# Node windows of 64 rows in two partition halves, and a rebuilt prologue, in a graph tensor-product kernel with layer norm

## The diff under test

A window now covers 64 nodes and 64 message rows instead of 128 and 112. Sixteen windows make an oct: eight lie in partitions 0 to 63 and eight in 64 to 127, read by eight transfers of two windows each. The mask has 512 columns instead of 1,024 on all 128 partitions, and the aggregation runs in tiles of 64 rows by 32 columns, the two halves alternating; the number of matmuls stays. A partition holds two neighbouring nodes of x and out, where it held four, so the contiguous pieces of those transfers are 1 KB instead of 2 KB. The stores of out are issued by ScalarE instead of SP. In the prologue the attributes are split in three pieces, the first of 512 columns a row, which feeds slots 0 and 1 without the way through DRAM; scaling is folded into other operations; the histogram gives way to a search: for each window edge a matmul picks the row of 400 destinations that it falls in, and VectorE and ScalarE count the smaller ones. The window offsets are stored before the flag is known, and the order of the prologue's parts on each engine is new.

```diff
-HT = 2
-RN = 4
+WN = 64
+RN = 2
+HT = OT // RN
+RT = 2
 QN = 32
-WE = 112
+WE = 64
+NR = 128
+NP = OT * P // WN // 2
 NO = 98
 LAG = 7
 WINS = 4
@@ -32,12 +36,13 @@
 TERMS = 5
 COEF = 10
 PARTS = 3
+AR = 10
 AP_ROWS, AP_COLS = 100, 5120
 E_ATTR = AP_COLS * AP_ROWS // COEF
-PIECES = (slice(0, 4 * QE), slice(4 * QE, AP_COLS))
+PIECES = (slice(0, QE), slice(QE, 4 * QE), slice(4 * QE, AP_COLS))
 DP, DC = 125, 400
-HCH = 100
-HB = 32
+DK = DP + 1
+NB = 2 * NP + 1
...
+            sp.wait_ge(s_hz, 1)
+            for part in range(PARTS):
+                for t in range(2):
+                    if part < 2:
+                        sp.wait_ge(s_hc, part + 1)
+                    else:
+                        sp.wait_ge(s_hl, 1)
+                    sp.dma_start(ht[part * COEF:(part + 1) * COEF, t * QE:(t + 1) * QE],
+                                 hp[part][t:AP_ROWS:AR, 0:QE]).then_inc(s_ht[0], 16)
             harmonics_sp(sp, 0)
+            harmonics_in(sp, 2)
...
+        def harmonics_in(sp, t):
+            k, r, first = t // AR, t % AR, t % WINS
+            need(sp, s_coef, 5 * (t - 3) + 5 if t >= WINS else 0)
+            sp.wait_ge(s_hw, 16 * PARTS * (1 if k < 1 else 2 if k < 4 else 3))
+            sp.dma_start(ht[0:PARTS * COEF, first * QE:(first + 2) * QE].rearrange("j (t c) -> j t c", t=2),
+                         harm_d.rearrange("(j r) c -> j r c", r=AR)[:, r:r + 2,
+                                                                    k * QE:(k + 1) * QE]).then_inc(s_ht[first // 2], 16)
...
+        def high_act(act, i):
+            act.wait_ge(s_cst, 16)
+            act.wait_ge(s_ha[i], 16)
+            nc.scalar.activation(hp[0][:, PIECES[i]], ha[:, PIECES[i]], ACT.Identity, scale=a_scale).then_inc(s_hc, 1)
+        def middle_act(act, i):
+            act.wait_ge(s_hr, i + 1)
+            nc.scalar.copy(hp[1][:, PIECES[i]], ha[:, PIECES[i]]).then_inc(s_hc, 1)
+        def rest_dve(dve, i):
+            dve.wait_ge(s_cst, 16)
+            dve.wait_ge(s_hc, 2 * i + 1)
+            nc.vector.scalar_tensor_tensor(ha[:, PIECES[i]], ha[:, PIECES[i]], a_scale, hp[0][:, PIECES[i]], ALU.mult,
+                                           ALU.subtract).then_inc(s_hr, 1)
+        def low_dve(dve, i):
+            dve.wait_ge(s_hc, 2 * i + 2)
+            nc.vector.tensor_tensor(hp[2][:, PIECES[i]], ha[:, PIECES[i]], hp[1][:, PIECES[i]],
+                                    ALU.subtract).then_inc(s_hl, 1)
+        def row_ps(odd):
+            return agg_ps[0:NO, 0:OT // 2, :] if odd else agg_ps[0:NO, OT // 2:OT, :]
+        def rows_pe(pe, pairs):
+            for i in pairs:
+                for odd in (True, False):
+                    if odd and i == NP:
+                        continue
+                    if odd:
+                        need(pe, s_cv, i)
+                    else:
+                        need(pe, s_ca, i)
+                    pe.wait_ge(s_sel, 1)
+                    pe.wait_ge(s_iota, 1)
+                    nc.tensor.matmul(row_ps(odd).rearrange("p j f -> p (j f)")[:, 0:DC + 1],
+                                     sel[0:DK, i if odd else NP + i, :], dhf[0:DK, :], start=True,
+                                     stop=True).then_inc(s_gr, 1)
+        def count_dve(dve, pairs):
             v = nc.vector
-            need(dve, s_hist, ch - 1)
-            for d in range(2):
-                last = v.tensor_tensor(
-                    oh[:, ch % 2, d, :, :], iota_b[:, :, :],
-                    qb[:, d, ch * HCH:(ch + 1) * HCH].unsqueeze(1).to_broadcast([DP, HB, HCH]), ALU.is_equal)
-            last.then_inc(s_oh, 1)
+            dve.wait_ge(s_iota, 2)
+            for i in pairs:
+                dve.wait_ge(s_gr, 2 * i + 1)
+                rows = row_ps(True).rearrange("p j f -> p (j f)")
+                v.tensor_scalar(less[0:NO, :], rows[:, 0:DC], cut[0:NO, i:i + 1], 0.0, ALU.is_lt, ALU.add,
+                                accum_out=inrow[0:NO, i:i + 1])
+                v.tensor_copy(full[0:NO, i:i + 1], rows[:, DC:DC + 1]).then_inc(s_cv, 1)
+        def count_act(act, pairs):
+            act.wait_ge(s_iota, 2)
+            for i in pairs:
+                act.wait_ge(s_gr, 2 * i + 2 if i < NP else 2 * NP + 1)
+                rows, c = row_ps(False).rearrange("p j f -> p (j f)"), NP + i
+                nc.scalar.activation(sign[0:NO, :], rows[:, 0:DC], ACT.Sign, bias=cut[0:NO, c:c + 1], scale=-1.0,
+                                     accum_out=inrow[0:NO, c:c + 1])
+                nc.scalar.copy(full[0:NO, c:c + 1], rows[:, DC:DC + 1]).then_inc(s_ca, 1)
...
+            v.tensor_scalar(upto[0:DK, :, :], edges[0:DK, :, :], dhf[0:DK, DC - 1:DC], None, ALU.is_le).then_inc(s_q, 1)
+            low_dve(dve, 0)
             dve.wait_ge(s_q, 2)
-            def scale(i):
-                v.tensor_scalar(ha[:, PIECES[i]], ha[:, PIECES[i]], a_scale, None, ALU.mult).then_inc(s_hs, 1)
-            def rest(i):
-                dve.wait_ge(s_hc, 2 * i + 1)
-                v.tensor_tensor(ha[:, PIECES[i]], ha[:, PIECES[i]], hp[0][:, PIECES[i]], ALU.subtract).then_inc(s_hr, 1)
-            def third(i):
-                dve.wait_ge(s_hc, 2 * i + 2)
-                v.tensor_tensor(hp[2][:, PIECES[i]], ha[:, PIECES[i]], hp[1][:, PIECES[i]],
-                                ALU.subtract).then_inc(s_hl, 1)
-            one_hots(dve, 0)
-            dve.wait_ge(s_cst, 16)
-            dve.wait_ge(s_ha, 32)
-            scale(0)
-            one_hots(dve, 1)
-            rest(0)
-            scale(1)
-            dve.wait_ge(s_tab, 64)
-            v.tensor_copy(dstf_tab[:, :], dst_tab[:, :]).then_inc(s_dstf, 1)
+            v.scalar_tensor_tensor(sel[0:DK, :, :], edges[0:DK, :, :], prev[0:DK, 0:1], upto[0:DK, :, :], ALU.is_gt,
+                                   ALU.mult).then_inc(s_sel, 1)
...
+            v.tensor_tensor(lo_f[0:NO, 0:NP], inrow[0:NO, 0:NP], full[0:NO, 0:NP], ALU.add)
+            v.scalar_tensor_tensor(lo_f[0:NO, NP:NB], inrow[0:NO, NP:NB], 0.5, full[0:NO, NP:NB], ALU.mult,
+                                   ALU.add).then_inc(s_lo, 1)
...
-        def histogram_pe(pe, chunks):
-            for ch in chunks:
-                pe.wait_ge(s_oh, ch + 1)
-                for c in range(HCH):
-                    last = nc.tensor.matmul(pro_ps[0:HB, 0:HB], oh[:, ch % 2, 0, :, c], oh[:, ch % 2, 1, :, c],
-                                            start=(ch == 0 and c == 0), stop=(ch == DC // HCH - 1 and c == HCH - 1))
-                last.then_inc(s_hist, 1)
...
             pe.wait_ge(s_mask, o + 1)
-            for j in range(OT):
-                h, col = j // RN, j % RN * QN
-                if j == PE_TILES:
-                    need(pe, s_yv, o)
-                for c in range(RN):
-                    last = nc.tensor.matmul(
-                        agg_ps[c * QN:(c + 1) * QN, j, :], mask[0:WE, ho, h * RN + c, col:col + QN],
-                        win[0:WE, w, h * RN + c, 0:P], start=(j >= PE_TILES),
-                        stop=(j == PE_TILES - 1 or j >= PE_TILES), tile_position=(0, c * QN))
-                if j % RN == RN - 1:
-                    last.then_inc(s_agg, 1)
+            for jj in range(OT // RT):
+                for b in range(RT):
+                    j = b * (OT // RT) + jj
+                    h, r = j // RN, j % RN
+                    if j == PE_TILES:
+                        need(pe, s_yv, o)
+                    for c in range(4):
+                        k = (h * 4 + c) % OT
+                        last = nc.tensor.matmul(
+                            agg_ps[c * QN:(c + 1) * QN, j, :],
+                            mask[b * WN:b * WN + NR // RT, ho, k, r * QN:(r + 1) * QN],
+                            win[b * WN:b * WN + NR // RT, w, k, 0:P], start=(j >= PE_TILES), stop=True,
+                            skip_group_check=(j < PE_TILES), tile_position=(b * WN if RT > 1 else 0, c * QN))
+                    if j % (OT // 2) == OT // 2 - 1:
+                        last.then_inc(s_agg, 1)
...
-                v.tensor_tensor(mask[0:WE, hn, :, :], iota_f[0:WE, :].unsqueeze(1).to_broadcast([WE, OT, P]),
-                                dloc[0:WE, hn, :].unsqueeze(2).to_broadcast([WE, OT, P]),
+                if RT > 1:
+                    dve.wait_ge(s_iof, 1)
+                else:
+                    dve.wait_ge(s_iota, 3)
+                v.tensor_tensor(mask[0:NR, hn, :, :], iota_f[0:NR, :].unsqueeze(1).to_broadcast([NR, OT, WN]),
+                                dloc[0:NR, hn, :].unsqueeze(2).to_broadcast([NR, OT, WN]),
                                 ALU.is_equal).then_inc(s_mask, 1)
...
+            if nodes and exists(at, s - LAG - 3, NO):
+                y3 = (o - 3) % WINS
+                act.wait_ge(s_norm, o - 2)
+                oct_io(act, (o - 3) * OT * P, o - 3 == NO - 1, out, False, on[:, y3, :, :], s_out[y3])
...
-                for i in range(OT // 2):
-                    sp.dma_start(win[0:WE, w, 2 * i:2 * i + 2, :],
```

(178 more changed lines are left out.)

141 lines of the change are left out of this document (65 added, 76 removed).

## What the kernel has to compute

```python
def _layernorm(x, axis=-1, eps=1e-05):
    m = jnp.mean(x, axis=axis, keepdims=True)
    v = jnp.var(x, axis=axis, keepdims=True)
    return (x - m) / jnp.sqrt(v + eps)
...
                seg = jnp.einsum('uvw,ijk,eui,evj->ewk', weights[k], _W3J[k], x1s, x2s, optimize='optimal') * _NORM[k]
                out = out.at[:, e:f].add(seg.reshape(E, mo * (2 * lo + 1)))
...
        i, j = (edge_index[0], edge_index[1])
        summand = _tensor_product(x[i], edge_attr, [w0, w1, w2, w3, w4])
        out = jax.ops.segment_sum(summand, j, num_segments=x.shape[0])
        return out / float(np.sqrt(NUM_NEIGHBORS))
    edge_index = jnp.stack([src, dst])
    x = _layernorm(x + _L0_gnn_ref(x, edge_index, edge_attr_9, L0_gnn_w0, L0_gnn_w1, L0_gnn_w2, L0_gnn_w3, L0_gnn_w4), axis=-1)
    return x
```

## Where the time went without the edit

| what | value |
|---|---|
| median time (lowest, highest) of 3 runs | 803.45 us (799.27, 803.82) |
| the profiled execution: its own time, its span | 796.28 us, 794.5 us |
| PE, DVE, ACT, POOL busy | 88%, 90%, 69%, 58% of the span |
| DMA share and rate from 300 to 400 us | 0.96, 288 GB/s |
| queue q1 (loads of x, windows and attributes, stores of out) | 151,879 packets, 156.89 MB, 66.1% of 16 engines |
| queue q0 (gathers) | 12,544 packets, 25.72 MB, 12.9% |
| queue q10 (stores of messages) | 14,112 packets, 25.90 MB, 9.0% |
| windows read per slot | 4 transfers of 112.9 KB |
| x read, out written per slot | 512.0 KB each |

### One profiled run, no edit

One profiled execution on the slowest core, in us unless ns is written; L12 is line 12 of the kernel. 1 busy time (PEld: TensorE's weight loads), 2 busy tenths in 40 slices (PEclk: granted clock), 3 DMA queues, 4 the chain that ended last, 5 costly groups with the idle time before them and its releaser, 6 DMA issues.

```text
span 794.5 us, 26828 instructions
## 1 busy us (share of the span) xinstructions
PE 700.5 (88%) x9520; PEld 419.1 (53%) x9520; DVE 712.2 (90%) x2111; ACT 551.6 (69%) x1378; POOL 457.1 (58%) x500
## 2 busy tenths in 40 slices
PE   3378899999999999999999999999999999999962
PEld 3363355555555555555555555555555555555541
DVE  4667689999999999999999999999999999999985
ACT  0312357777777777777777877777777777787787
POOL 2887587655666665666575665665565657652000
PEclk9999999999999999999999999999999999999998
DMA  7242799999999999999899999999999999999894
GB/s 151 76 136 68 203 255 255 298 299 263 295 309 286 271 303 293 288 281 321 263 310 290 275 301 300 276 304 270 302 298 272 322 267 297 290 290 282 261 311 155
DMA packets 178676, 210.29 MB, mean 265 GB/s; under 512 B 19073, under 2 KB 107518, under 8 KB 178435
## 3 DMA queue, kind: packets, MB, share of 16 engines
q1 hardware_dynamic: 151879, 156.89, 66.1%
q0 software_dynamic: 12544, 25.72, 12.9%
q10 hardware_dynamic: 14112, 25.90, 9.0%
HBM read 128.20 MB, written 80.23 MB: 262 GB/s over the span
## 4 chain that ended last, share of the span: by engine, by line
PE 67%; DVE 14%; issue 9%; DMA 5%; ACT 3%; SPq 1%; POOL 0%; POOLq 0%; DVEq 0%; ACTq 0%
PE agg_ps L518 24%; PE mt_ps L554 12%; PE agg_ps L531 10%; PE c_ps L505 9%; DVE prod L633 8%; PE mt_ps L557 7%; PE m_ps L544 5%; DVE both L578 2%; DMA dst_tab<-dst_tail 2%; ACT on L610 2%; PE agg_ps L431 2%; DMA xn<-x 1%; DVE dif L579 1%; SPq L757 1%; DMA msg_scratch<-mrow 1%
## 5 line engine op out<-in xcount | busy, mean ns | idle before, releaser
L469 POOL DMA_INDIRECT xg<-x,src_tab x392 | 431.1, 1100 | 150.3 <-issue 131.4
L610 ACT ACTIVATE on<-ha_y,nmr,rstd 128x128 f32<-128x128 f32 x784 | 322.2, 484 | 105.5 <-DVE nmr L600 105.4
L633 DVE TENSOR_TENSOR prod<-xts,c_ps 128x512 f32<-128x512 f32 x490 | 327.1, 673 | 50.1 <-PE c_ps L505 48.7
L518 PEld LDWEIGHTS agg_ps<-win,mask 112*32 112x32 f32 x6272 | 215.3, 109 | 98.2 <-issue 88.2
L518 PE MATMUL agg_ps<-win,mask 112*32 112x128 f32 x6272 | 245.9, 274 | 0.0
L505 PE MATMUL c_ps<-ht,gsel_sb 128*128 128x512 bf16 x490 | 166.2, 390 | 36.4 <-DVE prod L633 36.3
L570 DVE BATCH_NORM_STATS2 st<-ha_y 128x6 f32<-128x128 f32 x784 | 160.4, 276 | 0.1
L672 DVE TENSOR_TENSOR mask<-iota_f,dloc 112x1024 f32<-112x1024 f32 x98 | 119.3, 1218 | 0.0
L482 POOL TENSOR_TENSOR dloc<-win,node_base 112x8 f32<-112x8 f32 x98 | 21.5, 219 | 164.3 <-DMA win<-msg_scratch 133.7
L531 PE MATMUL agg_ps<-xn,cst_sb 128*128 128x512 f32 x196 | 101.5, 599 | 10.5 <-DMA xn<-x 5.6
L554 PE MATMUL mt_ps<-prod,w_sb 128*32 128x512 f32 x784 | 104.8, 607 | 0.0
(11 more groups left out here) (68 smaller groups left out, 343.9 us busy)
## 6 DMA issues: line engine op xcount, KB each, us to landing
xn<-x SPq DMA_DIRECT2D x97, 512.0 KB
out<-on SPq DMA_DIRECT2D x97, 512.0 KB
win<-msg_scratch SPq DMA_DIRECT2D x392, 112.9 KB
msg_scratch<-mrow ACTq DMA_DIRECT2D x98, 258.0 KB
xg<-x,src_tab POOLq DMA_INDIRECT x392
ht<-harm_scratch SPq DMA_DIRECT2D x49, 60.0 KB
ha_y<-attrT SPq DMA_DIRECT2D x1, 1800.0 KB
harm_scratch<-hp SPq DMA_DIRECT2D x3, 600.0 KB
```

The costliest lines, as they stand in the source:

```text
L469: pool.indirect_dma_start(out=xg[:, b, t, :], out_offset=None, in_=x[:, :], in_offset=bass.IndirectOffsetOnAxis(ap=src_tab[:, c:c + 1], ax ...
L518: last = nc.tensor.matmul(agg_ps[c * QN:(c + 1) * QN, j, :], mask[0:WE, ho, h * RN + c, col:col + QN], win[0:WE, w, h * RN + c, 0:P], star ...
L610: last = nc.scalar.activation(ot[:, j, :], yt[:, j, :], ACT.Identity, bias=nmr[:, sl, j:j + 1], scale=rstd[:, sl, j:j + 1])
L633: v.tensor_tensor(prod[:, h, c, :], xts[:, h, :], c_ps[c % 3][:, :], ALU.mult).then_inc(s_prod, 1)
```

## A guess before measuring

The prediction took the TensorE and VectorE loop (about 6.4 us per slot) and the transfers' packet time as bounds, expecting 7.0 us slots: 75 + 91 x 7.0 + 42 = 754 us, range 705 to 815 us.

## Timing with the edit

Slower: a run takes 25.2% more time than it did.

| | before | after |
|---|---|---|
| median time (lowest, highest) | 801.95 us (799.27, 803.82) | 1,004.98 us (998.74, 1,007.36) |
| ratio, 95% interval | | 1.252 (1.245 to 1.259): slower |
| profiled execution, its span | 796.28 us, 794.5 us | 1,007.36 us, 1,005.5 us |
| PE, DVE, ACT, POOL busy | 88%, 90%, 69%, 58% | 72%, 65%, 56%, 43% |
| DMA packets, mean rate | 178,676, 265 GB/s | 249,626, 216 GB/s |

The account below looks back on a forecast made before the run.

Parts of the forecast that it names:

- slot of 7.0 us: Steady part: expected slot length after the change, between the engines' 6.4 us and the transfers' limit, given some queue slack.
- the loop of TensorE and VectorE: Steady part: PSUM bank loop said to set the 7.17 us slot; by the engines it could fall to about 6.4 us.
- the packet time of the sixteen DMA engines: Steady part: 6.9 us per slot plus 0.8 to 0.9 us; slots take 7.75 us if no share above 1.0 holds.
- its sum: Whole kernel: 75 us to the first aggregation, 91 slots of 7.0 us, 42 us from the last edge slot: 754 us.
- strongest way to slower: Steady-part transfers: queues sustain no share above 1.0, slots take 7.75 us, time 822 us; slower in all had chance 0.16.
- Eight tiles side by side: Aggregation on TensorE: eight tiles instead of four at once, same number of records, taking 0.9 us off the loop.
- 0.8 to 0.9 us of packet time: Transfers per slot: added to 6.9 us for more window rows and twice as many half-size packets of x and out.
- near 75: Prologue: first aggregation to come near 75 us instead of 99.52 us, with the histogram gone and first inputs ready earlier.
- the sum had 42: End of the kernel: 42 us taken from the last edge slot to the end.

## Review

### Why the prediction was wrong

**The main cause.** The kernel got slower, 802 to 1,005 us, because SP, the engine that issues the window and x transfers, became the limit. The change doubled the window transfers of a slot from four to eight and raised what one costs SP from 341 to 599 ns (medians). With the register steps, the offset load, the x and attribute transfers, SP's instructions take 8.1 us per slot instead of 4.4; with their gaps, some 0.04 us each, they fill the 9.3 us of a slot in the steady part, and SP waits for others only 17.7 of 700 us. The mean interval between two masks, one per slot, went from 7.04 to 9.24 us. Shown by runs: the changed kernel with four window transfers of twice the rows, the same bytes in the same row packets (half of the windows then hold rows that belong elsewhere), took 811.8 us; the old kernel with nothing but its four transfers cut into eight at partition 64 took 978.4 us.

**The step that failed.** The forecast was 754 us with a range of 705 to 815. Its slot of 7.0 us was set between the loop of TensorE and VectorE (6.4 us) and the packet time of the sixteen DMA engines (7.75 us). It had no term for the engine that issues, although the diff doubles its transfers and SP already had 4.4 us of work in a 7.17 us slot. In the terms of its sum, 75 + 91 x 7.0 + 42 us, the runs showed 90.8 us to the first aggregation, 91 slots of 9.35 us (to the last product of the edges), and 63.6 us behind them, 1,005.5 us together: 214 of the 251 us that were missing are the slot. Its strongest way to slower, a DMA share that can't exceed 1.0, at 822 us, was also the wrong one: the share fell to 0.80, and with four window transfers on 64 partitions it held 1.10.

**Number and price.** With eight transfers kept but each spread over all 128 partitions (again with rows that belong elsewhere), an issue took 337 ns and the kernel 843.8 us. In the old kernel, eight transfers on 112 partitions (318 ns) took 860.5 us, against 978.4 us where half of them went to 64 partitions (610 ns in the trace). So in the changed kernel the lower price alone is worth 161 us; with four cheap issues, on 128 partitions, the time is 779.9 us (one run), 64 us less again. In the other order half the number is worth 193 us and the lower price then 32 us: the two multiply, and neither has a share of its own. One more issue per slot, the stores of out given back to SP, added 53 us to the changed kernel, 0.54 us each.

The Trainium skill, page "DMA: Bandwidth & Descriptors", section "Rules for kernel authors", advises against two transfers to disjoint partition halves and for one over 128 partitions, because both halves use the same DMA engines. The runs agree with the advice, 779.9 us with four transfers over 128 partitions against 1,005.0 us with eight over halves, but for the issuing engine's time more than the DMA engines': four transfers over halves took 811.8 us.

**What was right.** Eight tiles side by side did work: the aggregation's busy time fell from 245.9 to 124.0 us with 6,272 records in both. The Trainium skill, page "TensorEngine Tiling (Array Packing)", section "Theoretical Speedup", gives up to 2x where a dimension of the matmul is at most 64 (here the 64 rows of a window); the trace has 1.98. An undisturbed slot is 6.50 us where 6.4 us were forecast by the engines. With SP relieved by four issues over 128 partitions the first 90 intervals between masks took 7.04 us each (forecast 7.0) at a DMA share of 1.01 to 1.05, so only a kernel that does half of the issuing reaches the slot of the sum. That it fits is partly luck: the chain of that kernel has TensorE first (38%) and the transfers second (21%), so the transfers are not its only limit.

**Sizes that were off.** The sum put 0.8 to 0.9 us of packet time on a slot. By the three queues' shares of the span over 98 slots it went from 7.1 to 7.6 us, 0.5 us more, and to 8.2 us in the kernel with four window transfers on 64 partitions, so the term was of the right size but not the one that counted. From 200 to 600 us a packet of x or out with 2,048 bytes took 95 ns before, one of x with 1,024 bytes 54 ns and one of out 49 ns after, so the halves cost little more than the whole. The first aggregation came at 90.8 us instead of 99.5, not near 75: the chain of the new prologue holds the splitting of the last attribute piece between the edge slots, 2.87, 3.43 and 2.76 us one after the other on ScalarE, VectorE and ScalarE:

```profile
61.88 2.87 ACT hp L351
...
64.85 3.43 DVE ha_y L362
68.30 2.76 ACT hp L356
```

These are 9 of the 16 us of the forecast's gain that did not come. The end, behind the last product of the edges, took 64 us (46 before), where the sum had 42.

**TensorE's clock.** In the changed kernel the granted clock was 0.86 to 0.88 from 200 to 900 us, 1.00 before. TensorE stood idle for x 36 times in that stretch, 112.1 us together, and matmuls behind such a wait ran at the lower of its two levels, 1.2 instead of 2.4 GHz: eight records of weight products took 1.93 us behind the wait that ended at 511.36 us, where the granted clock was 0.64 from 511.30 to 516.00 us, and 1.06 us in the undisturbed slot before, at a clock of 1.00. The x addition took 847 ns on average instead of 599. In the changed kernel with four window transfers on 64 partitions the clock was 1.00 again in the steady part, so here it went with the waits. What it costs by itself was not separated.

**Open.** Why an issue into 64 partitions takes SP 599 ns and one into 112 or 128 takes 318 to 378 ns (medians). The price holds for both halves and from the first window on (the shortest of 784 is 598 ns), so it is not a wait for busy queues. Nor is it that fewer partitions cost more: into 48, the shortest of 392 issues took 320 ns.

### What to carry to other kernels

Count the transfers that each queue's engine issues in one round of a loop and price them by their own line in the trace, as a term beside the compute engines and the packet time: here eight at 0.6 us set a slot that the engines could do in 6.5 us. When windows or tiles are made smaller, keep the number of transfers, and measure an issue of the new width before it is multiplied: here the shortest was 598 ns for 64 partitions and 317 to 372 ns for 48, 112 and 128. An engine that shows no busy time can still be the limit: here SP's sign was that it waited for others only 17.7 of 700 us.

### What the runs showed of the hardware that had not been expected

- The time of an issue on SP went with the number of partitions far more than with the bytes: 598 ns at least for 64 partitions (two windows, 128 rows, or four windows, 256 rows), 320 ns for 48 (96 rows), 317 ns for 112 (112 or 224 rows), 332 ns for 128 (128 rows) and 372 ns for 128 (256 rows).
- With four window transfers, the same 164,134 packets of SP's queue took 59.1% of 809.6 us with windows on 64 partitions and 50.5% of 778.1 us with windows on 128, over sixteen engines: 46.6 and 38.3 ns each. The packets of x, which were the same in both, were slower too, 67.5 against 50.4 ns from 200 to 600 us. With eight transfers, where the share was only 0.80 and 0.96, the two widths had 38.9 and 38.0 ns. So a DMA share of 1.10 in one kernel moved 295 GB/s, and one of 1.05 in the other 316 GB/s. Share alone does not tell how much the queues can still move; why the packets took longer was not tested.
